# First projection weights loaded in four pieces, their low parts shared by VectorE and GpSimd, and another split of the low parts at the first block's end

## What was changed

In the first block's end GpSimd gets the low parts of pieces 0, 1 and 2 (it had 1 and 3), and VectorE does its four `whole` in a row and then the low part of piece 3 alone.

In the projection the weights of group 0 come in four DMAs of 256 KB, each with its own semaphore, before the load of group 1. ScalarE makes the high part of a quarter as soon as that quarter is there. The low parts are made by VectorE for quarters 0 and 2 and by GpSimd for 1 and 3, and TensorE waits for a quarter's low part just ahead of that quarter's three matmuls of tile 0. The counter `w_ready` no longer counts group 0, so later waits on it are for `grp * KT`, and the wait of the load of group 2 is for the two new counters.

```diff
-        low_on_gpsimd = [m for m in range(KT) if finish.low and finish.whole and m % 2]
+        low_on_gpsimd = [m for m in range(KT - 1) if finish.low and finish.whole]
...
-                def low(m):
-                    if finish.low and m not in low_on_gpsimd:
-                        dve.wait_ge(high_done, m + 1)
-                        finish.low(nc.vector, m, acc[:, m, :]).then_inc(low_done, 1)
-
                 for m in range(KT):
                     if finish.whole:
                         dve.wait_ge(sums, m + 1)
                         finish.whole(m, acc[:, m, :]).then_inc(whole_done, 1)
-                        if m:
-                            low(m - 1)
-                    else:
-                        low(m)
-                if finish.whole:
-                    low(KT - 1)
+                for m in range(KT):
+                    if finish.low and m not in low_on_gpsimd:
+                        dve.wait_ge(high_done, m + 1)
+                        finish.low(nc.vector, m, acc[:, m, :]).then_inc(low_done, 1)
...
+        first_in = [c.sem(f"qkv_first_in{k}") for k in range(KT)]
+        first_even, first_odd = c.sem("qkv_first_even"), c.sem("qkv_first_odd")
...
-                load(0, 0)
+                first = d["w1_qkv"][0].rearrange("p (k m) -> p k m", k=KT)
+                for k in range(KT):
+                    sp.dma_start(raw[0][:, k], first[:, k]).then_inc(first_in[k], 16)
                 load(1, 1)
...
-                        sp.wait_ge(w_ready, (grp + 1) * KT)
+                        if isinstance(grp, int) and grp == 0:
+                            sp.wait_ge(first_even, KT // 2)
+                            sp.wait_ge(first_odd, KT // 2)
+                        else:
+                            sp.wait_ge(w_ready, grp * KT)
                         load(grp + 2, slot)
...
+                def first_low(k):
+                    pool.wait_ge(w_hi, k + 1)
+                    nc.gpsimd.tensor_tensor(wl[0][:, k], raw[0][:, k], f32(wh[0][:, k]), ALU.subtract).then_inc(first_odd, 1)
...
-                for k in range(KT):
-                    low_part(0, 0, k)
+                for k in range(1, KT, 2):
+                    first_low(k)
                 cache.take_rows(pool, 0, 0)
...
-                    if k == 0:
-
-                        act.wait_ge(w_in[slot], (grp - slot) * 8 + 16)
+                    if isinstance(grp, int) and grp == 0:
+                        act.wait_ge(first_in[k], 16)
+                    elif k == 0:
+                        act.wait_ge(w_in[slot], (grp - slot) * 8 + 16 * slot)
...
+                def first_low(k):
+                    dve.wait_ge(w_hi, k + 1)
+                    nc.vector.tensor_tensor(wl[0][:, k], raw[0][:, k], f32(wh[0][:, k]), ALU.subtract).then_inc(first_even, 1)
...
                 dve.sem_inc(row_sums, 1)
+                for k in range(0, KT, 2):
+                    first_low(k)
                 dve.wait_ge(totals, 1)
...
-                    if tile == 0:
-                        pe.wait_ge(w_ready, (grp + 1) * KT)
+                    first = isinstance(grp, int) and grp == 0 and tile == 0
+                    if tile == 0 and not first:
+                        pe.wait_ge(w_ready, grp * KT)
...
                     for k in range(KT):
+                        if first:
+                            pe.wait_ge(first_odd if k % 2 else first_even, k // 2 + 1)
```

## The program it belongs to

```python
x = x + _L0_ffn_ref(_L0_cond_ref(x, ...), Wg, Wu, Wd, ag, au, ad)   # first block: state space filter, gated FFN
x = x + _L1_ffn_ref(_L1_cond_ref(x, Wq, Wk, Wv, Wo, ...), ...)      # second block: attention, then experts
x = x + _L2_ffn_ref(_L2_cond_ref(x, ...), ...)                      # low-rank adapters
x = x + _L3_ffn_ref(_L3_cond_ref(x, ...), ...)                      # low-rank, then ternary FFN

# first block, its end:                out = einsum('bsi,hi->bsh', silu(gate) * up, Wd) * ad
# second block, its start (attention): q = x @ Wq.T ; k = x @ Wk.T ; v = x @ Wv.T   (32, 8 and 8 heads of 128)
#   q, k = rope(rmsnorm(q) * q_norm_w), rope(rmsnorm(k) * k_norm_w)
```

## Baseline

| | |
|---|---|
| median of the runs | 1762.86 us (3 runs, 1762.11 to 1763.69) |
| profiled execution | 1761.89 us, its span 1760.1 us |
| TensorE busy | 1616.0 us, 92% of the span |
| VectorE, ScalarE, GpSimd busy | 1148.3, 867.1, 666.7 us (65, 49, 38%) |
| end of the first block, last matmul starts | 262.38 us |
| first load of the projection issued | 271.98 us |
| first matmul of the projection | 282.48 us |
| projection's last matmuls | 588.3 us |

### Its profile

How to read it: one execution, slowest core, us unless ns; L and a number is a source line. 1 busy time by engine, 2 the same in 40 slices (tenths; PEclk the granted TensorE clock), 3 DMA queues, 4 the chain that set the end, 5 groups by cost and what they waited for, 6 DMA issues and landing times. The chain is left out here.

```text
span 1760.1 us, 34382 instructions
## 1 busy us (share of the span) xinstructions
PE 1616.0 (92%) x9904; PEld 1418.7 (81%) x9904; DVE 1148.3 (65%) x2923; ACT 867.1 (49%) x2027; POOL 666.7 (38%) x678
## 2 busy tenths in 40 slices
PE   4899895999999799999999999999899986769988
PEld 3788674888887699999999999998788874557767
DVE  6444545999994388888888888886644524653663
ACT  2211113545543499999999999987111113521110
POOL 0122125556554255555555555553322204540000
PEclk9999997999999899999999999999899968979999
DMA  4511255344334478888888888886554448820112
GB/s 157 198 48 48 94 157 179 109 126 131 106 127 138 174 248 299 284 269 285 291 282 273 287 293 274 278 280 187 176 145 137 122 156 315 301 78 25 60 48 90
DMA packets 222129, 319.97 MB, mean 182 GB/s; under 512 B 19858, under 2 KB 164914, under 8 KB 219892
## 3 DMA queue, kind: packets, MB, share of 16 engines
q1 hardware_dynamic: 201156, 243.97, 42.6%
q0 software_dynamic: 20912, 75.25, 12.6%
HBM read 265.06 MB, written 54.02 MB: 181 GB/s over the span
## 5 line engine op out<-in xcount | busy, mean ns | idle before, releaser
L1277 POOL TENSOR_SCALAR a_pn<-a_pr,a_rc 128x544 f32<-128x544 f32 x256 | 195.9, 765 | 276.2 <-DVE a_rc L1401 272.9
L1459 PE MATMUL a_oo<-a_ptm,a_vb 128*128 128x128 f32 x2048 | 271.2, 275 | 3.2 <-DMA a_vb<-in_v_rows,a_vidx 1.2
L1459 PEld LDWEIGHTS a_oo<-a_ptm,a_vb 128*128 128x128 f32 x2048 | 253.2, 191 | 7.2 <-issue 5.5
L1392 DVE CUSTOM_DVE_ANT_0 a_sm<-a_sc,a_mask 128x544 f32<-128x544 f32 x256 | 185.4, 724 | 52.2 <-PE a_sc L122 46.7
L1328 ACT ACTIVATE a_pr<-a_sm,a_mx 128x544 f32<-128x544 f32 x256 | 192.2, 751 | 53.2 <-DVE a_mx L1392 50.6
L1374 DVE TENSOR_TENSOR a_kl<-a_kb,a_kh 128x544 fp32r<-128x544 f32 x256 | 186.0, 727 | 0.4 <-ACT a_kh L1311 0.4
L120 PE MATMUL a_sc<-a_kh,xh 128*128 128x256 f32 (+1 forms) x512 | 169.7, 331 | 10.2 <-DVE a_kl L1374 10.2
L120 PE MATMUL q_acc<-q_wh,xh 128*128 128x512 f32 x384 | 159.5, 415 | 9.7 <-POOL q_wl L956 9.3
L1311 ACT ACTIVATE a_kh<-a_kb 128x544 fp32r<-128x544 f32 x256 | 166.9, 653 | 0.0
L1445 PE MATMUL a_tpm<-ident_sb,a_pn 128*128 128x128 f32 x1024 | 153.9, 273 | 1.3 <-DVE a_ptn L1357 1.3
L122 PE MATMUL q_acc<-q_wh,xl 128*128 128x512 f32 x384 | 152.6, 397 | 0.0
(11 more groups left out here) (310 smaller groups left out, 3793.2 us busy)
## 6 DMA issues: line engine op xcount, KB each, us to landing
a_kb<-in_kT_pages SPq DMA_DIRECT2D x512, 128.0 KB, 4.5
qk_scr<-q_st SPq DMA_DIRECT2D x80, 256.0 KB, 2.3
gu_raw<-in_w_gu SPq DMA_DIRECT2D x33, 512.0 KB, 3.9
a_qk<-qk_scr SPq DMA_DIRECT2D x32, 512.0 KB, 6.1
o_scr<-a_ob SPq DMA_DIRECT2D x31, 512.0 KB
rope<-in_w_e SPq DMA_DIRECT2D x30, 512.0 KB, 5.9
q_raw<-in_w_qkv SPq DMA_DIRECT2D x12, 1024.0 KB, 5.3
slots_raw<-in_w_o SPq DMA_DIRECT2D x32, 256.0 KB, 2.7
```

The source lines that it names most:

```text
L1277: nc.gpsimd.tensor_scalar(pn[v][:], pr[v][:], rc[:, v:v + 1], 1.0, ALU.mult, ALU.mult).then_inc(normed, 1)
L1392: nc.vector.tensor_tensor_reduce(out=sm[v][:], in0=sc[v][:, SCORES], in1=mask[s][:], scale=-ATT_SCALE, scalar=3e38, op0=ALU.add, op1=ALU.m ...
L1459: nc.tensor.matmul(oo[:, v, :], vb[s][:, j, h * D:(h + 1) * D], ptm[u % 4][:, j, :], start=j == 0, stop=False)
```

## A guess before measuring

TensorE was taken to bound the stretch up to the first projection's end, with slack only at the seam before it. Terms -1.3, -6.4 and +0.3 sum to -7.4 us, giving a median of 1755.5 us, range 1753.2 to 1758.8.

## On the chip

The edit hardly moved the run time (-0.3%).

| | before | after |
|---|---|---|
| median of 20 runs each, us | 1763.04 | 1757.07 |
| least and most, us | 1760.97 to 1765.51 | 1754.80 to 1762.36 |
| span of the profiled execution, us | 1760.1 | 1755.5 |

The change makes the kernel faster: ratio 0.997, 95% interval 0.9964 to 0.9976, that is 4.2 to 6.3 us; the medians differ by 5.97. The forecast was 7.4 us and a time of 1755.5, so the time lies 1.6 us above the forecast.

What follows compares the result with a forecast made beforehand.

Steps and rivals of the forecast that it cites:

- What bounds: From 250 to 592 us TensorE bounds the kernel, so what the seam before the projection gives up should reach the end.
- the rival's 1757.4: Projection's start: the quarters land together with the whole, so splitting the load does nothing; 1757.4 us, chance 13%.
- A: First block's end: VectorE's last low part, locked out by GpSimd's third, ends at 270.3; gain 1.3 us, bounds 0.9 to 2.2.
- The rival without exclusion: Block's end and first tile: VectorE and GpSimd don't exclude each other, block gain 2.2 us, tile cost 0; 1754.3 us, 10%.
- B: Projection's start: first TensorE product 4.1 us after the first load issue, not 10.50; gain 6.4 us, lower bound 4.2.
- C: Projection's first tile: TensorE waits for VectorE's second low part, delayed beside GpSimd's; cost 0.3 us, bounds 0 and 0.5.
- The sign for this: Projection: the prediction is wrong if the shift of its end is smaller than that of its start; 7.4 us expected.
- The clock: Projection's start: TensorE still starts cold at half clock; the term is 0, between +0.45 and -0.8 us.
- GpSimd's cover: After GpSimd's low parts: its index copy and four gathers still finish before its next addition, with 3.1 us of 5.5 left.
- the rival of the slow gathers: GpSimd's gathers, beside VectorE's reductions, end over 10.5 us later than reckoned and delay TensorE's transposes; slower, 1767 us, 2%.
- The sum: Whole seam: -1.3 at the block's end, -6.4 to the first product, +0.3 in the first tile, together -7.4 us.

Runs made afterwards that it cites:

- e8: Changed kernel, but group 0's weights load in two halves and the block's low parts are split two and two between GpSimd and VectorE; one time 1754.56 us.
- e11: Changed kernel with contiguous quarters, group 1's load held until they land, and block low parts split two and two; 1755.26 us against 1762.97 before, ratio 0.9950.
- e9: The changed kernel run again with no edit; 1757.61 us, ratio 0.9966 against the kernel before.
- e6: Changed kernel, but group 0's weights come in one 1 MB load; shared low parts and part-by-part waits stay; one time 1756.82 us.
- e10: Same kernel as e6 (one 1 MB load for group 0, otherwise the changed kernel), with timed runs; 1758.37 us, ratio 0.9972 against the kernel before.
- e3: Changed kernel, but the load of group 1 and the keys are held back until quarter 3 has landed; one time 1754.43 us.
- e12: Same kernel as e3 (changed kernel with group 1's load and the keys held back), run again; one time 1756.94 us.
- e1: Kernel before with only the first block's end changed, projection as before; 1762.83 us against 1763.82 before, ratio 0.9993.
- e7: Changed kernel, but GpSimd makes all four low parts of the projection's first weights; one time 1754.49 us.
- e2: Kernel before with only the projection changed, first block's end as before; 1759.00 us, ratio 0.9981 against the kernel before.
- e5: Changed kernel with each quarter contiguous in memory and group 1's load held until quarter 3 has landed; one time 1760.07 us, on another chip.

## Afterwards

### Where the prediction was right, and where it missed

**What bounds.** That TensorE has no slack up to attention, so that the seam's gain reaches it whole, held: 311.1 and 311.2 us from the first square to the first score product. The gain of the seam itself was 1.2 us smaller than forecast, and the time of 1757.07 lies nearer to the rival's 1757.4 than to the forecast of 1755.5. That the rival's number fits is luck: its mechanism, no quarter ahead of the whole, is refuted by quarters 0 and 1 at 3.2 and 3.9 us.

**A, the block's end.** Forecast 1.3, measured 1.45. VectorE's low part takes 2.00 us and ends at 270.54, 1.08 behind GpSimd's three (269.46), as the row at 1290.85 of the earlier trace rows had it. Of the 0.15 us left over half is my rounding of 1.38 to 1.3. The rival without exclusion is refuted: its 2.2 us were to be had only by the other split, in e8 (2.19) and e11 (2.23).

**B, the first product.** Forecast 6.4, measured 5.86. The steps behind the landing were right, 0.66 to the low part, 0.69 for it, 0.06 to TensorE. The landing was not: 3.23 us instead of 2.67, and 3.04 in e9. The row I took, was for a load of another matrix whose 256 KB lie in one piece; with contiguous quarters it is 2.76, which shows that the layout of the rows was part of the 0.5 us. I had looked at the size of that load and not at how its rows lie.

**C, the first tile: this step failed.** I forecast 0.3 us, on the lock between VectorE and GpSimd. TensorE did wait on VectorE's second low part, but that ran undisturbed in 0.69 us; it was asked for late, since ScalarE's high part of quarter 2 started 6.97 us after the first issue and not at 3.9 to 4.4. The waits are 0.81 and 0.33 us, and the tile is 1.12 longer. The sign for this that I had written down came true: the first product of the projection starts 7.03 us earlier than before, the last one only 5.91 (582.43 for 588.34). The wrong assumption was that a load issued 0.4 us later lands 0.4 us later. The rival "quarters land together" put it down for all of them; in fact the first two came early and the last two came even later than the whole megabyte had (4.82). And where the two engines did meet as I had imagined, in e6 and e10, VectorE got in between and TensorE did not wait: the lock exists, but I took the worse of two orders for the rule.

The Trainium skill, DMA: Bandwidth & Descriptors, Queues, rings and completion order, says that descriptors are taken in ring order but that completion is not first in, first out. I had read the first half as if it set a time for each landing. No run here shows a quarter landing ahead of an earlier one; what the trace shows is a gap in order: ScalarE had done two high parts by 274.04 + 1.27 = 275.31 and got the next quarter at 277.78, 2.47 us later, though the four loads were issued within 1.75 us.

**The clock.** I set 0, between +0.45 and -0.8. TensorE was 3.4 us at half clock instead of 4.0, which would give 0.3 us, inside the bounds. The tile doesn't show them: less its two waits it took 6.03 - 1.14 = 4.89 us, against 4.91 before, since products beside the two stops are slower (the first ones behind them 0.50 us each, where the others at full clock take 0.40). e3 and e12 with 6.3 and 6.5 us are outside what I had allowed.

**GpSimd's cover.** Forecast 3.1 us left, measured 1.54 ([1.54] before the addition at 287.95): the last low part ended 9.6 us after the issue for my 6.4, and the reductions were later too. TensorE wasn't delayed, and the rival of the slow gathers didn't occur.

**The sum.** 7.4 + 0.15 (A) - 0.54 (B) - 0.82 (C and clock) = 6.19 in the seam. In this pair of profiled executions the last product of the first block came 0.28 us later after, attention took 2.5 us more and what follows it 1.3 less (540.4 and 539.1 us from its last score product's start to the end): 6.19 - 0.28 - 0.1 - 2.5 + 1.3 = 4.6, the difference of the spans. Of attention's 2.5 us, 1.7 are the fall of the clock at 1169.7, and 0.8 are the longer wait ahead of it (2.0 for 1.2). Both lie outside the edited sections, and e3 against e12 shows that the fall comes and goes with one kernel's text. Since both executions of the changed kernel have it, I can't exclude that it comes more often there.

Two small losses do go with the kernel. The time of an execution is 1.65 to 1.80 us longer than its span in every run of before, e1 and e7 whose span is on record, and 1.98 to 2.16 in every run of the others: 0.3 us of the seam's gain that no row within the span shows. And TensorE's second wait for `a_kl`, 3.5 us into attention, is 0.38 us in these three and 0.74 to 0.76 in the other eleven; against before, 0.1 to 0.3 us of that are left at the 449th score product. What sets the three apart is that VectorE makes no low part of the weights at the projection's start; how that would cost either is not shown. The timed medians are lower by 5.97 and 5.36 (after and e9) for seams shorter by 6.19 and 6.28, and by 4.82, 4.60 and 7.71 (e2, e10, e11) for 5.40, 5.49 and 8.58: the gain of the seam arrives, less 0.2 to 0.9 us, which lies within each interval but on the same side in all five.

### What to carry over

When a load is cut so that work can begin on its first piece, reckon the last piece as landing later than the whole did: here by 0.7 to 1.1 us with what is issued behind it held back, and by 1.1 to 2.9 us without (against 4.74 us in the kernel before). Holding it back and keeping each piece contiguous in memory gave the earliest first square of all (8.93 and 9.06 us). Most of such a gain may come from handing on the work behind the load piece by piece (4.1 to 4.4 of 4.8 us here), so try that alone first. The four loads added 0.4 to 0.8 us to that in the seam. Where two engines lock each other out, give each a stretch of its own: two and two, one after the other, beat three and one side by side by 0.74 us.

### What the runs showed of the hardware that I had not expected

- VectorE's `thr` operation on 3 columns at 279.24 took 1.21 us and its twin at 280.48 took 0.17. GpSimd's low part ran from 279.15 to 280.42. In e6 and e10, again beside GpSimd's, it took 1.05 and 1.06. The Trainium skill, SBUF — State Buffer, Who interferes with whom, counts the tensor-scalar operations among those that can take the shared ports. Here it was harmless, as nobody waited for it until the first reduction.
- The time at half clock after a start on an idle array was 3.4 to 6.5 us over fourteen profiled executions of the same start. The two longest, 6.3 and 6.5, are the two of the kernel that holds the large load back with strided quarters; e5 and e11, which hold it too, have 3.6 and 3.9. What makes the difference was not tried.
- For the same loads, the third quarter's high part started 6.97, 6.31, 6.88 and at most 4.6 us after the first issue (after, e2, e9, e7). With the cut the two megabytes of groups 0 and 1 were there after 8.6 to 10.1 us, and after 7.3 to 7.6 in two whole loads.
- The mean granted clock from 600 to 1210 us reads 1.00 in before and in after, and yet it hides a fall to 0.50 for 3.4 us in after, which costs 1.7. Windows of 2 us show it.
- Single executions of kernels that differ only in the seam differ by up to 2.5 us in attention, and by up to 8.7 us from the output projection's last product L120 to the first of `l_acc<-xh,lr_hi_w_wb`. Had I judged e5 by its time (1760.07), the better seam would have looked like a loss.
